# Attention steps of a hybrid block: residual sum and statistics in one VectorE block behind level 3

**Profiler page.** The page is one execution under the profiler, slowest core; times in us unless marked ns, Lnnn a source line. Parts: engine busy times, 40 slices in busy tenths (PEclk is TensorE's granted clock), DMA queues, the critical chain, the costliest instruction groups (busy, mean ns, idle before and its releaser), DMA issues. The chain is left out here.

```text
span 459.8 us, 8760 instructions; the slowest of 8 cores (454.3 to 459.8 us)
## 1 busy us (share of the span) xinstructions
PE 362.7 (79%) x3089; PEld 235.2 (51%) x3089; DVE 366.3 (80%) x715; ACT 277.7 (60%) x602; POOL 199.8 (43%) x282
## 2 busy tenths in 40 slices
PE   0919878796667679999878896795597799999965
PEld 0515554545564346666555554453255566666643
DVE  1396879898868888999988988854898799999861
ACT  2232254534468768888797559747759767775631
POOL 2250434526144666776584335342135334563220
PEclk9967799999756989999998898677989999999996
DMA  7930000000000000000000000000000000000000
GB/s 180 233 80 2 0 3 1 3 2 1 2 0 0 2 1 1 1 2 0 2 1 1 0 2 0 2 0 0 2 0 19 7 23 3 25 23 24 24 24 24
DMA packets 9614, 8.31 MB, mean 18 GB/s; under 512 B 1873, under 2 KB 9314, under 8 KB 9570
## 3 DMA queue, kind: packets, MB, share of 16 engines
q1 hardware_dynamic: 9570, 7.74, 6.4%
HBM read 5.64 MB, written 2.10 MB: 17 GB/s over the span
## 5 line engine op out<-in xcount | busy, mean ns | idle before, releaser
L1204 PE MATMUL banks<-gateT,f_xT 128*128 128x192 f16 (+1 forms) x384 | 75.8, 349 | 30.2 <-ACT f_xT L1305 30.2
L1142 POOL TENSOR_TENSOR f_t<-f_t,f_inverse 128x960 f32<-128x960 f32 (+2 forms) x38 | 60.7, 1597 | 87.0 <-DVE f_inverse L1564 86.8
L1204 PEld LDWEIGHTS banks<-gateT,f_xT 128*128 128x128 f16 x384 | 36.7, 107 | 61.1 <-ACT f_xT L1305 35.8
L1204 PE MATMUL banks<-upT,f_xT 128*128 128x512 f16 (+1 forms) x384 | 67.8, 316 | 0.0
L1534 DVE SCALAR_TENSOR_TENSOR f_total<-f_magic,f_t 128x960 f32<-128x960 f32 (+2 forms) x38 | 39.3, 1034 | 25.5 <-ACT f_magic L1315 25.4
L1204 PEld LDWEIGHTS banks<-upT,f_xT 128*128 128x128 f16 x384 | 33.9, 100 | 17.0
L1507 DVE TENSOR_REDUCE f_scale<-f_t 128x60 f32<-128x960 f32 (+2 forms) x38 | 37.6, 990 | 4.4 <-ACT f_t L1346 1.5
L1549 DVE SCALAR_TENSOR_TENSOR f_on_grid<-f_magic,f_total 128x960 f16<-128x960 f32 (+2 forms) x38 | 37.9, 999 | 0.6
L1305 ACT ACTIVATE f_xT<-banks 128x512 f16<-128x512 f16 x32 | 18.9, 589 | 27.1 <-PE banks L1198 27.1
L1315 ACT ACTIVATE f_magic<-f_t 128x960 f32<-128x960 f32 (+2 forms) x38 | 33.2, 873 | 3.0 <-POOL f_t L1142 2.7
L1499 DVE SCALAR_TENSOR_TENSOR f_t<-banks,units,f_silu 128x704 f32<-128x704 f32 x32 | 28.1, 879 | 8.3 <-ACT f_silu L1334 8.2
(11 more groups left out here) (191 smaller groups left out, 866.5 us busy)
## 6 DMA issues: line engine op xcount, KB each, us to landing
x_res<-L_attn_a_x SPq DMA_DIRECT2D x4, 512.0 KB, 8.8
out<-x_res SPq DMA_DIRECT2D x8, 256.0 KB, 2.1
w_rows<-L_ffn_w_down SPq DMA_DIRECT2D x1, 704.0 KB, 12.1
w_rows<-L_ffn_w_gate SPq DMA_DIRECT2D x1, 640.0 KB, 7.9
w_rows<-L_ffn_w_up SPq DMA_DIRECT2D x1, 640.0 KB, 10.7
w_qkg<-L_attn_a_Wq SPq DMA_DIRECT2D x1, 128.0 KB, 3.8
w_qkg<-L_attn_a_Wk SPq DMA_DIRECT2D x1, 128.0 KB, 3.7
w_qkg<-L_attn_a_Wg SPq DMA_DIRECT2D x1, 128.0 KB, 3.9
```

The lines of the kernel that those rows point to most:

```text
L1142: nc.gpsimd.tensor_tensor(t, t, broadcast(inverse[:, blocks].unsqueeze(2), [P, count, QBLOCK]), ALU.mult).then_inc(t_ready, 1)
L1204: last = nc.tensor.matmul(out[:, first:end], xT[:, n % 2, c], w[:, side, wc, first:end], start=j == 0, stop=j == len(passes) - 1)
```

**Starting point.**

| what | us |
| --- | --- |
| time, median of 3 runs | 464.52 |
| lowest and highest | 464.22, 465.89 |
| the profiled execution's own time | 461.64 |
| its span, slowest core | 459.8 |
| spans of the 8 cores | 454.3 to 459.8 |

**Task.**

```python
def _gla(x, Wq, bq, Wk, bk, Wv, bv, Wg, bg, Wo, bo, gamma, beta):
    q = x @ Wq + bq
    k = x @ Wk + bk
    v = x @ Wv + bv
    g = sigmoid(x @ Wg + bg)
    def step(state, qkvg):
        qt, kt, vt, gt = qkvg
        state = gt[:, :, None] * state + kt[:, :, None] * vt[:, None, :]
        return state, einsum('bs,bst->bt', qt, state)
    _, outs = scan(step, init, (q, k, v, g))
    y = x + outs @ Wo + bo
    return layernorm(y) * gamma + beta

x = x + _gla(_layernorm(x), ...)     # x: 16 x 1024 x 256, q, k, v, g: 128 wide
x = x + _ffn(_layernorm(x), ...)     # weights and inputs quantized to fp4 in blocks of 16
x = x + _ssm(_layernorm(x), ...)
x = x + _ffn(_layernorm(x), ...)
```

**Change tried.** The order of work inside an attention step changes on four engines; the arithmetic stays the same. VectorE does decays of level 3 directly after level 2, then the residual sum, the statistics of y and those of the next group's x in one block, and then level 4. GpSimd starts one long instruction (a beta add or the third weight's multiply) once level 3's decays are done; the first two multiplies keep their place. TensorE issues both halves of level 4, then all four q and k products; g moves from level 6 to 5 and v from 7 to 6. ScalarE computes the weights' magnitude after q instead of ahead of the transposed copies.

```diff
--- before.py
+++ after.py
@@ -404,8 +404,9 @@
     rounds = len(quantizer.rounds)
 
 
-    MULTIPLY_STEP, MAGNITUDE_STEP, ROUND_STEP = [0, 1, 2], [1, 2, 3], [1, 2, 3]
-    BETA_STEP = [0, 1, 3, 4]
+    MULTIPLY_STEP, MAGNITUDE_STEP, ROUND_STEP = [0, 1, 3], [1, 2, 3], [1, 2, 3]
+    BETA_STEP = [1, 2, 4, 4]
+    MIDDLE = 4
 
     def rounds_at(k, place):
         if (k, place) not in turn_places:
@@ -462,6 +463,13 @@
         def step(k, p, parts=ALL):
             if k == 0:
                 pool.wait_ge(biases_in, BIASES)
+            if live(k - 1, groups):
+
+                pool.wait_ge(decay_ready, STEPS * (k - 1) + HALVES * MIDDLE)
+                if k in BETA_STEP:
+                    add_beta(BETA_STEP.index(k))
+                elif k in MULTIPLY_STEP:
+                    quantizer.multiply_on_pool(pool, MULTIPLY_STEP.index(k))
             if 1 in parts and live(k - 2, groups):
 
                 n = k - 2
@@ -496,7 +504,7 @@
                     pool.wait_ge(y_ready, k - 1)
                 nc.gpsimd.tensor_tensor(residual[:, p], norm[:], broadcast(bo_all[:].unsqueeze(1), [P, T, D]),
                                         ALU.add).then_inc(bo_ready, 1)
-            if k in MULTIPLY_STEP:
+            if k in MULTIPLY_STEP[:2]:
                 quantizer.multiply_on_pool(pool, MULTIPLY_STEP.index(k))
             if 2 in parts and live(k - 2, groups):
 
@@ -505,8 +513,8 @@
                 pool.wait_ge(z_ready, k - 1)
                 nc.gpsimd.tensor_tensor(y[:], y[:], broadcast(gamma_all[:].unsqueeze(1), [P, T, D]),
                                         ALU.mult).then_inc(scaled_ready, 1)
-            if k in BETA_STEP:
-                add_beta(BETA_STEP.index(k))
+            if k == groups:
+                add_beta(groups - 1)
 
         return step
 
@@ -607,22 +615,24 @@
                 for half in range(HALVES):
                     if b:
                         level(n, r, i, half)
-                    if k == 0 and i == 4 and half == 0:
-                        pe.wait_ge(weights_in, WEIGHTS)
-                    if a and i == 4:
-                        pe.wait_ge(normT_ready, DC * k + half + 1)
-                        if half == 0 and k >= 1:
-                            pe.wait_ge(v_ready, k)
-                        project(0, 2, half, q_done)
                     if a and i == 5:
-                        project(1, 0, half, k_done)
+                        project(2, 1, half, g_done)
                     if a and i == 6:
-                        project(2, 1, half, g_done)
-                    if a and i == 7:
                         if half == 0:
 
                             pe.wait_ge(q_ready, k + 1)
                         v_product((2 * half, 2 * half + 1), k, half == 1)
+                if i == MIDDLE:
+                    if k == 0:
+                        pe.wait_ge(weights_in, WEIGHTS)
+                    if a:
+                        if k >= 1:
+                            pe.wait_ge(v_ready, k)
+                        for c in range(DC):
+                            pe.wait_ge(normT_ready, DC * k + c + 1)
+                            project(0, 2, c, q_done)
+                        for c in range(DC):
+                            project(1, 0, c, k_done)
                 if i >= 8 - PLACES:
                     turn(k, i - 8 + PLACES)
             if b:
@@ -683,8 +693,6 @@
                     last = nc.scalar.activation(norm[:, t], tile(k, t), ACT.Identity, scale=x_rstd[:, p, t:t + 1],
                                                 bias=x_shift[:, p, t:t + 1])
                 last.then_inc(norm_ready, 1)
-                if k in MAGNITUDE_STEP:
-                    quantizer.magnitude_on_scalar(act, MAGNITUDE_STEP.index(k))
                 for c in range(DC):
                     act.wait_ge(normT_done, DC * k + c + 1)
                     if c == 0 and k >= 1:
@@ -696,6 +704,8 @@
                 if k >= 2:
                     act.wait_ge(out_done, k - 1)
                 nc.scalar.activation(qk[:, p, 0], proj_ps[:, 2], ACT.Identity, bias=b_qkg[:, 0:1]).then_inc(q_ready, 1)
+                if k in MAGNITUDE_STEP:
+                    quantizer.magnitude_on_scalar(act, MAGNITUDE_STEP.index(k))
                 act.wait_ge(k_done, k + 1)
                 nc.scalar.activation(qk[:, p, 1], proj_ps[:, 0], ACT.Identity, bias=b_qkg[:, 1:2]).then_inc(k_ready, 1)
             for place in range(PLACES - 1):
@@ -787,6 +797,7 @@
                 xk = x_res[:, bass.ds((k - 3) * T, T), :]
                 nc.vector.tensor_tensor(xk, y[:], xk, ALU.add).then_inc(x1_ready, 1)
             decays(2)
+            decays(3)
             if c:
 
                 if k >= 3:
@@ -795,18 +806,11 @@
                 dve.wait_ge(bo_ready, k - 1)
                 nc.vector.tensor_tensor(y[:], y_ps[:].rearrange("p b (t d) -> p (b t) d", d=D), residual[:, p],
                                         ALU.add).then_inc(y_ready, 1)
-            decays(3)
-            if c:
                 dve.wait_ge(y_ready, k - 1)
                 for t in range(T):
                     last = nc.vector.bn_stats(ybn[:, t], y[:, t])
                 last.then_inc(ybn_ready, 1)
                 dve.wait_ge(ybn_ready, k - 1)
-            decays(4)
-            if k == 1:
-                quantizer.lifts_on_vector(dve)
-            round_part(0)
-            if c:
                 for t in range(T):
                     last = nc.vector.bn_aggr(y_mv[:, t], ybn[:, t])
                 last.then_inc(y_stats, 1)
@@ -816,25 +820,21 @@
                     dve.wait_ge(x_stats, k + 1)
                 if k >= 1:
                     dve.wait_ge(x_shift_ready, k)
-
-            def statistics(tiles):
-                if ahead:
-                    for t in tiles:
-                        nc.vector.bn_stats(bn[:, t], tile(k + 1, t)).then_inc(bn_ready, 1)
-
-            statistics((0, 1))
+                for t in range(T):
+                    nc.vector.bn_stats(bn[:, t], tile(k + 1, t)).then_inc(bn_ready, 1)
+                dve.wait_ge(bn_ready, T * (k + 2))
+                for t in range(T):
+                    last = nc.vector.bn_aggr(x_mv[:, 1 - p, t], bn[:, t])
+                last.then_inc(x_stats, 1)
+            if k == 1:
+                quantizer.lifts_on_vector(dve)
+            decays(4)
+            round_part(0)
             if b:
                 decay(n, r, 5, 0)
             round_part(1)
-            statistics((2, 3))
-            if ahead:
-                dve.wait_ge(bn_ready, T * (k + 2))
             if b:
                 decay(n, r, 5, 1)
-            if ahead:
-                for t in range(T):
-                    last = nc.vector.bn_aggr(x_mv[:, 1 - p, t], bn[:, t])
-                last.then_inc(x_stats, 1)
             if k == 0:
                 dve.wait_ge(constants_in, CONSTANTS_IN)
                 quantizer.scales_on_vector(dve)
```

**Estimate beforehand.** The prediction took VectorE, nearly always busy in the attention stage and alternating with TensorE's levels, as the bound; 4.6 + 2.5 - 0.9 - 1.6 - 0.6 = 4.0 us gained gave 460.5 us, range 456.5 to 465.0.

**Effect.** New time over old: 0.994, so faster.

The changed kernel takes 463.03 us (median of 8 runs, 460.61 to 468.57) against 465.98 us before (8 runs, 464.22 to 467.47). The ratio is 0.994, 95% interval 0.9911 to 0.9969: 0.6% faster, 2.8 us of 466. In the run of 468.57 us two cores of one die were granted a lower TensorE clock (0.86 and 0.85), and the ratio leaves it out.

What follows compares the result with a forecast made beforehand.

Steps and rivals of the forecast that it cites:

- The held products give back 4.6 us: Step starts in attention: VectorE's first two products no longer held by GpSimd; about 1.9 us first step, 0.9 at three more.
- Level 7 no longer waits for the v product, 2.5 us: Attention, level 7: no longer behind TensorE's v product; a 2.13 us wait and two of 0.2 to 0.3 go.
- The 1.87 us wait at level 4 goes, but level 5 waits instead, nothing in all: Attention: level 4 ahead of the projections loses its 1.87 us wait; level 5 then waits for four projection products; counted nothing.
- Waits behind levels 2 and 3 cost 0.9 us: Attention: without the residual sum between levels 2 and 3, VectorE waits some 0.3 us per step, 0.9 together.
- The third weight's magnitude behind q costs 1.6 us: Attention: third weight's scaling (2.59 us) and ScalarE's magnitude (1.36 us) inside the step hold VectorE's rounding some 1.6 us.
- Beta in the short block costs 0.6 us: First attention step: beta in its short block adds 0.6 us.
- its way to a slower kernel: Attention: four projections on a falling clock and late magnitude delay level 5 and rounding over 2 us in three steps; 467 us; slower 0.11.

**Why the prediction was right in direction and too large.**

The forecast was 460.5 us, 4.0 us gained; 2.8 to 3.0 were measured (463.03 against 465.98 us, ratio 0.994). Of the 2.5 us between 460.5 and 463.03, 1.5 are the kernel before, which took 464.52 us in the three runs that the forecast started from. The main cause is the one it named first: GpSimd's long instructions no longer run into the start of VectorE's next step. With GpSimd's old order alone put back into the changed kernel, the kernel took 1.0044 of the time before and its attention stage was 108.23 us, as in the kernel before, where the changed kernel has 105.38. (That the two are equal is chance: on core 1 the products were held for 3.6 us in all instead of 5.2, and the other engines' new order gave nothing for it; in the third step, held in both, it cost 0.77 us.) In that same kernel, at the full clock, the third step took 24.37 us on two cores whose products were held and 23.35 on five whose products were not. With the beta adds left out of the kernel before, its stage fell to 104.69, though the whole kernel's ratio of 0.9967 (0.9926 to 1.0008) is not clear of 1. The stages are of one profiled execution each, medians of the 8 cores.

The traces show the mechanism: VectorE's product is held until GpSimd's instruction ends. In five places of four kernels a held product ends 0.28 or 0.29 us after GpSimd's instruction. GpSimd ends at 70.68, the product at 70.96; 41.83 and 42.11 (both with the beta adds alone moved behind the third level); 82.64 and 82.92 (beta left out, the gamma product holds); 33.77 and 34.05 (the kernel before); 32.97 and 33.26 (GpSimd's old order put back). In the first step the two products were held in turn, the first by the weight's multiply, which ends at 31.28, and the second by the beta add, which ends at 33.77. The kernel before, core 6:

```profile
28.47 2.81 POOL L198 TENSOR_TENSOR w_t<-w_rows,w_inverse 128x1536 f32<-128x1536 f32 x1 [4.38 <-DVE w_inverse L135]
...
30.47 1.09 DVE L743 TENSOR_TENSOR qk<-qk,g 128x256 f32<-128x256 f32 x1
...
31.48 2.56 DVE L743 TENSOR_TENSOR qk<-qk,g 128x256 f32<-128x256 f32 x1
```

The Trainium skill, page "SBUF — State Buffer", section "Who interferes with whom", describes this as an exclusive lock on a port pair that a VectorE instruction with two SBUF inputs contends for against a GpSimd instruction that reads SBUF, held for the whole instruction. The traces agree: 1.35 and 2.04 us for products that last 0.42 alone. The section also says that a VectorE instruction with at most one SBUF input, outside its two-port modes, doesn't contend; this agrees too, as a residual sum out of PSUM stayed at 1.22 us and the statistics at 1.41 beside a beta add of 2.35 us.

Step by step:

- "The held products give back 4.6 us." Right in kind, a little small: the products fell from 3.57 to 1.42 us at the first step and from 1.78 to 0.76 at three more, 2.15 + 3 x 1.02 = 5.2 us (on three of the eight cores one of the later three had not been held).
- "Level 7 no longer waits for the v product, 2.5 us." This step failed. The wait of 2.13 us was read on core 6, where the granted clock was 0.64 up to the masking product and 0.50, the level of 1.2 GHz, in the last 3.1 us of it. Of the other seven cores one waits 0.91 us there (at 0.64) and six not at all. Core 2 had 1.00 in its last 4 us, and its product at the same place shows no wait worth listing:

```profile
51.59 0.43 DVE L758 TENSOR_TENSOR qk<-qk,total 128x256 f32<-128x256 f32 x1
```

  With TensorE's old order put back into the changed kernel, the stage did not grow by 2 us, it shrank by 0.91 to 104.47. Waits at level 7 did return there, but in other steps: 0.41 us in the second step on two cores at the full clock and 1.6 to 1.9 on six with a stretch of low clock, and 0.22 in the third on all eight. At the full clock the new order was worth about 0.2 and 0.4 us in these two steps, and the first step lost more. Over the stage the term of 2.5 us was worth nothing.
- "The 1.87 us wait at level 4 goes, but level 5 waits instead, nothing in all." Half right. On core 2 two waits of 0.67 and 1.68 us stood before the level 4 products of the first step; in the changed kernel both are gone, and level 5 shows no wait for TensorE, as VectorE first waits 0.72 us there for the first weight's magnitude (with that magnitude early, 0.25 us for TensorE come up). They are also gone with TensorE's old order put back, so it is VectorE's block in front of level 4 that covers them.
- "Waits behind levels 2 and 3 cost 0.9 us." Smaller: in the third step no new wait is listed at levels 2 and 3. In the first the wait at level 3 is 0.86 us instead of 0.69.
- "The third weight's magnitude behind q costs 1.6 us." It cost 0.52. But the first weight's magnitude, which the forecast did not count, cost 0.72 to 1.80 us, core by core.
- "Beta in the short block costs 0.6 us." About 0.35: one small product behind the first statistics takes 0.48 us instead of 0.13.
- Not in the sum: TensorE's clock, which the forecast named only in its way to a slower kernel. In the first step the part up to the masking product shortened by 2.87 us (median of the cores, 21.77 to 18.90), and 1.62 us of it were given back at once in the part behind (5.99 to 7.61), where the granted clock is 0.58 to 0.63 on seven cores (0.74 on the eighth) instead of 1.00, and two output products take 0.64 us instead of 0.39. With TensorE's old order put back this part was 5.99 us again, and a stretch of low clock lengthened the second step to 25.95 us (median). On five cores of the changed kernel the second step took 24.2 to 24.3 us; the kernel before needed 25.04 us on two cores with the full clock and a held start, and 24.01 on two cores whose start was not held.

So the gain at the four starts, 5.2 us, came out as 2.85. The first step kept 1.39 us: 2.87 in its first part less the clock's 1.62 in its second (the medians differ a little from the sum). The third, 23.60 against 23.36 us, kept 0.24 of its 1.02, with 0.52 of the rest lost to the magnitude's wait. That the forecast came within 1.1 us of the gain is partly luck: the waits at level 4, 1.3 to 2.5 us by core and counted as nothing, stood against the 2.13 us that six cores didn't have, and neither the first magnitude nor the clock was in the sum. What decides where the low clock falls isn't shown by these runs. Nor is it settled what it is worth to compute the first two weights' magnitude early, as the kernel before did: put back alone it gave a ratio of 0.9882 (interval 0.9795 to 0.9968) and a stage of 100.8 to 102.5 us on four cores that had 103.3 to 105.4 in the changed kernel, part of which is the clock. With GpSimd's old order put back the median ratio is 1.0044 though the stage equals that of the kernel before; that rest of 2 us isn't explained, and its interval begins at 1.0002. Putting back VectorE's order alone was not tried, so what its block adds is in part argued. The beta adds moved without it gave only 0.8 us of stage (107.45 us, ratio 0.9989), with products of level 4 held for 0.9 and 1.6 us. But that kernel also kept the gamma product's hold in the third step, and on four cores it waited 2.13 us at level 7 of the first step at a clock of 0.50.

**What to carry to other kernels.**

Where VectorE multiplies two SBUF tensors and GpSimd has work of microseconds, look at the length of the same instruction in several places: a hold shows as a longer instruction, not as idle time. Put GpSimd's long instructions beside VectorE work that reads PSUM or has one input, and make that work as long as the GpSimd instruction. Beside a product of two SBUF tensors the hold only moves (0.42 us became 1.35 and 2.04), unless VectorE would have waited there anyway. Read a wait for TensorE on more than one core, with the granted clock beside it, before it goes into a sum.

**What the hardware did that was not expected.**

The hold works both ways: GpSimd's product of 4 columns, 0.20 us elsewhere in the same trace, lasts 1.53 us beside a VectorE instruction of 1.48 us. GpSimd, core 1 of the changed kernel:

```profile
42.35 0.20 POOL L493 TENSOR_TENSOR x_shift<-x_mv,minus_one 128x4 f32<-128x4 f32 x1
...
71.56 1.53 POOL L493 TENSOR_TENSOR x_shift<-x_mv,minus_one 128x4 f32<-128x4 f32 x1
```

and VectorE there:

```profile
71.55 1.48 DVE L218 SCALAR_TENSOR_TENSOR w_t<-w_magic,w_t 128x1280 f32<-128x1280 f32 x1
```

The other surprise is that less TensorE work ahead was followed by a lower clock in one pair of kernels and more work in another. In the last 6.35 us before the masking product of the changed kernel (core 2) TensorE was busy for 4.18 us at a clock of 1.00, and it had 0.58 behind it; with its old order put back it was busy for 5.09 of 6.36 us and had 1.00 behind it. With the first two magnitudes early it was busy for 5.81 of 6.49 us and had 0.80. So the busy time of that stretch alone doesn't tell the clock that follows.
